# Applying the first LayerNorm chunk by chunk between the groups of the second FFN product

**Profiler page.** The page is one execution under the profiler, slowest core; times in us unless marked ns, Lnnn a source line. Parts: engine busy times, 40 slices in busy tenths (PEclk is TensorE's granted clock), DMA queues, the critical chain, the costliest instruction groups (busy, mean ns, idle before and its releaser), DMA issues.

```text
span 3344.6 us, 55049 instructions; the slowest of 8 cores (3324.2 to 3344.6 us)
## 1 busy us (share of the span) xinstructions
PE 2836.3 (85%) x21120; PEld 2082.9 (62%) x21120; DVE 1956.7 (59%) x5582; ACT 463.2 (14%) x979; POOL 19.0 (1%) x26
## 2 busy tenths in 40 slices
PE   1999999999106998998998998998998998998988
PEld 0444444444004777777777777777777777777776
DVE  0333443443577556777656777656777656777655
ACT  0323223322001110100110100110100110100100
POOL 0000000000000000000000000000000000000000
PEclk9999999999657999999999999999999999999999
DMA  8112221220570000000100000000000000000000
GB/s 123 26 30 46 51 47 30 51 51 17 172 251 26 20 20 26 20 20 20 33 20 26 20 20 20 33 20 26 20 20 20 32 20 26 20 20 20 26 14 26
DMA packets 109809, 128.08 MB, mean 38 GB/s; under 512 B 3936, under 2 KB 102240, under 8 KB 108528
## 3 DMA queue, kind: packets, MB, share of 16 engines
q1 hardware_dynamic: 71936, 83.89, 7.5%
q0 software_dynamic: 20976, 23.89, 5.1%
q10 hardware_dynamic: 16640, 16.78, 1.7%
HBM read 98.07 MB, written 50.33 MB: 44 GB/s over the span
## 4 chain that ended last, share of the span: by engine, by line
PE 75%; DVE 17%; DMA 3%; issue 2%; another core or an unknown queue 2%; ACT 0%; DVEq 0%; ACTq 0%; SPq 0%
PE pb L221 66%; PE pb L218 7%; DVE x_sb L568 3%; DVE x_sb L574 3%; DVE htmp8b L721 2%; DVE htmp8b L663 2%; DVE xq_sb L670 2%; DVE htmp8b L728 2%; DVE hq_sb L736 1%; DMA wstage_a<-w1T 1%; DMA wstage_a<-w2T 1%; PE pb L554 1%; PE pb L559 1%; DVE wstage_a L465 1%
## 5 line engine op out<-in xcount | busy, mean ns | idle before, releaser
L221 PE MATMUL pb<-xq_sb,w1q 128*128 128x256 bf16 x7168 | 959.8, 283 | 158.8 <-DVE row L521 155.2
L221 PE MATMUL pb<-hq_sb,w2q 128*128 128x256 bf16 x7936 | 904.8, 274 | 71.5 <-DVE hq_sb L736 71.5
L221 PEld LDWEIGHTS pb<-xq_sb,w1q 128*128 128x128 bf16 x7168 | 719.4, 101 | 290.3 <-issue 179.2
L221 PEld LDWEIGHTS pb<-hq_sb,w2q 128*128 128x128 bf16 x7936 | 775.1, 98 | 181.9 <-issue 89.9
L611 DVE SCALAR_TENSOR_TENSOR r_sb<-pb,b2q,x_sb 128x256 bf16<-128x256 f32 x256 | 123.2, 481 | 632.6 <-PE pb L218 632.6
L221 PE MATMUL pb<-xb,winT_sb 128*128 128x512 bf16 x1792 | 430.7, 380 | 70.3 <-DMA xb<-xT 66.9
L721 DVE TENSOR_SCALAR htmp8b<-pb,b1q 128x256 f32<-128x256 f32 x1024 | 425.1, 476 | 41.7 <-DVE hq_sb L736 29.1
L221 PEld LDWEIGHTS pb<-xb,winT_sb 128*128 128x128 bf16 x1792 | 174.8, 98 | 283.7 <-issue 77.2
L218 PE MATMUL pb<-xq_sb,w1q 128*128 128x256 bf16 x1024 | 288.3, 282 | 0.0
L736 DVE TENSOR_SCALAR hq_sb<-htmp8b 128x256 bf16<-128x256 f32 x1024 | 230.5, 289 | 27.3
L728 DVE TENSOR_SCALAR htmp8b<-htmp8b 128x256 f32<-128x256 f32 x1024 | 230.4, 289 | 27.2
(11 more groups left out here) (95 smaller groups left out, 1798.1 us busy)
## 6 DMA issues: line engine op xcount, KB each, us to landing
outT<-ob SPq DMA_DIRECT2D x32, 1024.0 KB, 4.5
xb<-xT POOLq DMA_DIRECT2D x16, 1024.0 KB, 12.1
r1s<-r_sb ACTq DMA_DIRECT2D x16, 1024.0 KB, 5.9
r1ld<-r1s SPq DMA_DIRECT2D x32, 512.0 KB, 4.2
wstage_a<-w1T SPq DMA_DIRECT2D x4, 2048.0 KB, 9.9
wstage_b<-w1T SPq DMA_DIRECT2D x4, 2048.0 KB, 10.1
wstage_a<-w2T SPq DMA_DIRECT2D x4, 2048.0 KB, 9.7
wstage_b<-w2T SPq DMA_DIRECT2D x4, 2048.0 KB, 9.0
```

The source lines that it names most:

```text
L221: E.matmul(o, l, r, **kw))
```

**Timings so far.**

- time, median of 2 runs: 3335.13 us (3332.71 to 3337.56)
- profiled execution, its own time: 3346.17 us
- its span on the slowest core, core 1: 3344.6 us (all cores 3324.2 to 3344.6)
- TensorE matmul busy: 2836.3 us, 85%
- VectorE busy: 1956.7 us, 59%
- ScalarE busy: 463.2 us, 14%
- chain that ended last, by engine: PE 75%, DVE 17%, DMA 3%
- chain: apply of LayerNorm (L568, L574): 3% and 3%
- mean granted TensorE clock, core 1: 0.939

**Computes.**

```python
x = _layernorm(x + ssm(x))               # ssm: W_in, scan over 4096 steps, W_C, W_out
def fixed_quant(x, width, frac):         # clip(round(x * 2**frac), imin, imax) / 2**frac
    ...
h   = fixed_quant(x, 8, 4) @ quant(w1).T + quant(b1)     # 1024 -> 4096
h   = relu(fixed_quant(h, 8, 4))
out = fixed_quant(h, 8, 4) @ quant(w2).T + quant(b2)     # 4096 -> 1024
x   = _layernorm(x + out)
```

**Modification.** LayerNorm 1 is no longer applied as eight subtracts and then eight multiplies behind the second product. A closure does one chunk, subtract and then multiply; chunks 0 to 3 are emitted behind the evictions of groups 4 to 7 of the second product, chunks 4 to 7 behind the loop. In the first two turns, which have no second product, all eight chunks are emitted in that form where the apply stood before. `guard` is the eviction that must have read the chunk of `x1_sb`. The rounding behind it, and LayerNorm 2, are as before.

```diff
+                def ap1_chunk(c, guard=None, _s1=src1, _d1=dst1,
+                              _st=ap1_state):
+                    bmb1_, brs1_, tvrs1_ = ap1_state["bc"]
+                    wait("V", "tm", tvrs1_)
+                    if guard:
+                        wait("V", "vd", guard, selfdep=True)
+                    v1 = op("V", lambda E, c=c, b=bmb1_, s=_s1[c], d=_d1[c]:
+                            E.tensor_tensor(out=d, in0=s, in1=ln_slice(b, TB),
+                                            op=ALU.subtract), inc="vd")
+                    wait("V", "vd", v1, selfdep=True)
+                    v2 = op("V", lambda E, c=c, b=brs1_, d=_d1[c]:
+                            E.tensor_tensor(out=d, in0=d, in1=ln_slice(b, TB),
+                                            op=ALU.mult), inc="vd")
+                    _st["last"] = (v1, v2)
...
                     if e == 3 and do1:
-                        bmb1, brs1, tvrs1 = emit_bcasts(rows1, rows1_vd, sv1)
+                        ap1_state["bc"] = emit_bcasts(rows1, rows1_vd, sv1)
+                    if e >= 4 and do1:
+                        ap1_chunk(e - 4, guard=r2_vds[e - 4])
...
             elif do1:
-                bmb1, brs1, tvrs1 = emit_bcasts(rows1, rows1_vd, sv1)
+                ap1_state["bc"] = emit_bcasts(rows1, rows1_vd, sv1)
             if do1:
-                if do3:
-                    wait("V", "vd", r2_vd, selfdep=True)
-                apply1_vd = emit_apply(src1, dst1, bmb1, brs1, tvrs1)
+                first = 4 if do3 else 0
+                for c in range(first, DC):
+                    ap1_chunk(c, guard=(r2_vds[c] if do3 else None))
+                bmb1_, brs1_, _ = ap1_state["bc"]
+                free_bank(bmb1_, "vd", ap1_state["last"][0])
+                free_bank(brs1_, "vd", ap1_state["last"][1])
+                apply1_vd = ap1_state["last"][1]
                 r1ld_free_V[t1] = apply1_vd
```

More of the change, by code:

```diff
@@ L591, in build_nc @@
                 dst1 = [x1_sb[:, p1, c, :] for c in range(DC)]
+                ap1_state = {"last": None}
+                def ap1_chunk(c, guard=None, _s1=src1, _d1=dst1,
[12 more added lines that the diff above has]
+                    _st["last"] = (v1, v2)
                 bm1, tvm1 = mm_group([(ones_bf[:], src1[c]) for c in range(DC)],
```

**After the run.** Run time stayed within half a per cent, down by 0.29%.

The changed kernel takes 3330.91 us (median of 40 runs), the kernel before 3341.84 us (39 runs beside them). The ratio is 0.9971, with a 95% interval of 0.9963 to 0.9978: about 10 us faster, where 40 us were forecast.

The account below looks back on a forecast made before the run. TensorE was taken to bound the second product, VectorE the tail and first product; 1.45 us off each of 30 turns (43 us), less 1.3 us in each of two turns, net 40 off 3335: 3295 us, range 3283 to 3310.

Parts of the forecast that it names:

- the tail: VectorE's work behind the second product's last group: 1.45 us less per turn, 43 us in 30 turns.
- The forecast's own terms for the new apply: First LayerNorm's apply in the tail: five subtracts at 0.52, four multiplies at 0.33, the last at 0.53: 4.43 us, before 5.69.
- The loss to the waits: In the apply, every multiply now waits for its own subtract; this takes back about half a microsecond per turn.
- the two turns without a second product: Turns that run all sixteen apply operations alternating, predicted 1.3 us worse each.
- come off each turn one for one: VectorE time taken off the tail behind the second product shortens each turn equally: about 1.45 us.
- the slow clock left out of the sum: Behind TensorE's 5.13 us stop after the second product: clock 0.54 of full for 4.6 us, covered by four finished groups.
- its strongest rival: Earlier restart after the long stop doubles the 4.6 us low clock; turn up to 0.7 us longer, about 3355 us; slower by over 2%: 0.03.

**Why the prediction was wrong.**

The forecast was 3295 us, 40 us less than before; measured were 3330.9 us against 3341.8, a ratio of 0.9971 (0.9963 to 0.9978). The direction was right, the size wrong by a factor of four, and the time lay above the range of 3283 to 3310.

**The main cause.** The second product grew, because TensorE now runs part of it at the lower of its two clock levels. Ahead of its first matmul TensorE stops for about 2 us, waiting for VectorE to round the last set into `hq_sb`. Before, the granted clock stayed at the level of 2.4 GHz behind that stop in all turns but each core's first. In the changed kernel it is at 1.2 GHz for up to 3.4 us behind it in 124 of 240 turns (30 turns on 8 cores). There TensorE is the limit, nothing covers the loss, and the first group of 31 matmuls takes up to 5.21 us instead of 3.54. On average the second product went from 29.48 to 30.23 us per turn, 23 us over 30 turns. With 18 matmuls that nobody reads put into that stop it took 29.41 us in every turn and the ratio was 0.9904 (0.9883 to 0.9925), that is 32 us gained instead of 10; the same 18 matmuls in the kernel before gave 0.9998 (0.9970 to 1.0027).

**Why it follows the shorter tail.** The tail is VectorE's work between the last eviction of the second product and the first one of the first product, 11.56 us before. With the moved chunks left in place and the tail brought back to 11.52 us by dummy operations, the low clock behind the stop was left in 26 of 240 turns. With nothing moved and the tail cut to 10.20 us by leaving out four multiplies, it was there in 70 of 120. So the shorter tail brings it, and the work moved into the second product is not needed for it. The length of the stop alone does not decide it: of stops of 2.00 to 2.25 us, first turns left out, it followed none of 104 before and all 55 after, and in the changed kernel a stop of 2.48 us was followed by it in one turn and not in another. What the shorter tail also changes is when the stops come. That this is what decides fits these rows, but is argued: no run moved a stop in time and left all else as it was.

**Right: the tail.** The forecast took six of sixteen apply operations out, added a wait in front of every multiply and came to 1.45 us less per turn. The traces show 11.56 to 10.13 us, 1.43 less. (The forecast's own terms for the new apply, five at 0.52, four at 0.33 and one at 0.53, add up to 4.45 us and not to its 4.43; 4.47 were measured.) Before, eight operations ran in 2.74 us; now a chunk takes 0.85 us (0.51 from subtract to multiply, 0.34 to the next subtract). The loss to the waits was sized rightly, and so were the two turns without a second product: 1.3 us worse each were forecast, 1.36 measured on core 1.

**Wrong: "come off each turn one for one".** This step failed: that VectorE time taken off the tail shortens the turn by as much. It assumed that the other stages keep their length when one gets shorter. They did not: 1.43 us came off the tail, 0.76 went into the second product and 0.17 into the first, and 0.50 were left. The 0.76 are the low clock behind the short stop, since with that stop filled the second product took 29.41 us. Of the 0.17 a part stays open: with both stops filled and no low clock in any turn the first product still took 30.81 us, 0.07 more than before.

**Half right: the slow clock left out of the sum.** TensorE has a second, longer stop, behind the second product (5.2 us before, 3.7 now), with a low stretch behind it too. The forecast looked at this one alone, called it covered by four finished groups, and named as its strongest rival that it gets longer and is no longer covered. It is mostly covered: with both stops filled and no low clock in any turn the ratio was 0.9909 (0.9888 to 0.9930), no better than with the short stop alone filled. The rival's mechanism exists, but is small. In the kernel with the short stop filled, a turn whose first product had 4.8 us at the low clock shows an eviction that waits 0.59 us instead of 0.17 for its group (start, length, operation, idle before):

```profile
2027.51 1.27 DVE L751 TENSOR_SCALAR htmp8b<-pb,b1q 128x256 f32<-128x256 f32 x3 [0.17 <-DVE hq_sb L766]
...
2029.38 0.48 DVE L751 TENSOR_SCALAR htmp8b<-pb,b1q 128x256 f32<-128x256 f32 x1 [0.59 <-PE pb L225]
```

In that turn the first product took 31.7 us, where the shortest take 30.7. Averaged over the turns of that kernel, the low stretches behind the long stop cost 0.20 us (31.01 with the short stop filled, 30.81 with both). This is also where most of the last 8 us went, from the 32 gained with the short stop filled to the 40 forecast: the first product was 0.27 us per turn longer than before. The forecast never asked what the clock does behind the other stop, the short one, where no finished group covers anything and where, before the change, the clock had fallen in first turns alone.

**What to carry to other kernels.**

Where TensorE stops more than once per turn of a loop, list every stop with the granted clock behind it, and ask of each what covers a stretch at half clock; shortening one stage can bring a stop that was free to cost time. A gain on another engine is then worth the shorter stage less what the clock takes back, here 1.43 us less 0.93. If a short stop sits right in front of a stage that TensorE limits, filling it with matmuls nobody reads can keep the clock up: 18 of them per turn were worth 22 us here, and nothing that showed in the kernel where the clock had not fallen.

**What the runs showed of the hardware.**

- A stop of the same length is followed by the low clock or not, in one execution of one kernel: behind a stop of 2.48 us the first group took 5.02 us in one turn and 3.54 in another. The Trainium skill ("TensorE: Matmul & The Clock Gate", "Part 1: The HAM clock gate") says that the number of slow matmuls at a kernel's start varies from run to run with the phase of the activity monitor. The traces agree in so far as the low clock comes and goes from turn to turn within one run, behind equal stops; that it is such a phase which decides here, no run shows.
- The same page of the Trainium skill, under "HAM oscillation", describes a loop in which every turn starts cold behind a wait of about 3 to 5 us, and counts the loss as half of the time at the low clock. The trace agrees with the loss where nothing covers it: a low stretch of 3.41 us lengthened the group of 31 matmuls by 1.67. It agrees with "every turn" for the long stop of 3.7 us, behind which 237 of 240 first products hold more than 0.5 us at the low clock. Behind the short stop of about 2 us, below the page's waits, the low clock came as well, in 124 of 240 turns.
- The turns of the changed kernel fall into two kinds. On core 1 those without low clock in the second product last 70.2 to 71.2 us, those with it 71.6 to 72.2, and before nearly all lasted 71.6 to 72.0. The loop thus stayed near its old length in half of its turns though 1.43 us of VectorE's work had left its tail. What sets the moment at which the clock falls stays open.
- Some turns hold another 0.35 us of VectorE idle time, before as after (tails of 11.84 us beside 11.49 before). In the changed kernel's trace one such gap is 0.46 us in front of a rounding that otherwise starts 0.11 us behind the operation it waits for. Its cause stays open.
